# Expert stages of a vision tower: the gate*up product kept in PSUM, its cast moved to ScalarE, weight splits placed elsewhere

## What was changed

Gate and up cycle through three PSUM banks (0, 1 and 7). The clipped up and the product are written back into the up half of the bank. ScalarE casts the product from there to bf16, after its copies for the chunk, and VectorE subtracts with the product read from PSUM. ScalarE's silu of chunk q now waits for the product of chunk q-2, and gate and up of chunk q for the split of chunk q-3. GpSimd splits three experts of the second layer in experts 1, piece by piece between the scatters, three during attention (starting when the layer norm ahead of attention has been written, not when its input has), and three in experts 2.

```diff
-SPLIT_ATTN = 7
+SPLIT_SOON = 3
+SPLIT_ATTN = 6
...
+        def hidden_bank(chunks, q, c):
+            return (0, 1, 7)[c if chunks == 3 else q % 3]
...
@@ TensorE
-                    ge(pe, sem(f"silu_done{L}"), q - 1)
-                    ge(pe, sem(f"up_done{L}"), q - 1)
-                    o_ = ps[:, r, 0:2 * CHUNK]
+                    if isinstance(n, int) and q == 2:
+                        pe.wait_ge(sem(f"slots{L}"), 1)
+                    if not isinstance(n, int) or q >= 3:
+                        pe.wait_ge(sem(f"h_split{L}"), q - 2)
+                    o_ = ps[:, hidden_bank(CH, q, c), 0:2 * CHUNK]
...
@@ ScalarE
+                        hidden = ps[:, hidden_bank(CH, q, c)]
                         act.wait_ge(sem(f"gu_mm{L}"), q + 1)
-                        ge(act, sem(f"h_split{L}"), q - 1)
-                        nc.scalar.activation(t.gs[:, r, :], ps[:, r, 0:CHUNK], ACT.Silu).then_inc(sem(f"silu_done{L}"), 1)
+                        if not isinstance(n, int) or q >= 2:
+                            act.wait_ge(sem(f"h_made{L}"), q - 1)
+                        nc.scalar.activation(t.gs[:, r, :], hidden[:, 0:CHUNK], ACT.Silu).then_inc(sem(f"silu_done{L}"), 1)
                         if c == 0 and not (isinstance(n, int) and n == lay.tiles - 1):
                             turned_x(n + 1, 1 - par)
                         if not isinstance(n, int) or q >= 2:
                             turned_h(q - 2, r)
+                        act.wait_ge(sem(f"h_made{L}"), q + 1)
+                        if not isinstance(n, int) or q >= 2:
+                            act.wait_ge(sem(f"th_mm{L}"), q - 1)
+                        nc.scalar.activation(t.hb[:, r, 0, :], hidden[:, CHUNK:2 * CHUNK],
+                                             ACT.Copy).then_inc(sem(f"h_high{L}"), 1)
...
@@ GpSimd
+            for part in range(2):
+                split(1, 0, [part])
             for n in range(L0.tiles):
                 place(0, n, n % 2)
+                if n + 2 < 4 * SPLIT_SOON:
+                    if (n + 2) % 4 >= 2:
+                        ge(pool, sem("placed0_0"), 16 * (n // 2 + 1))
+                        ge(pool, sem("placed0_1"), 16 * ((n + 1) // 2))
+                    split(1, (n + 2) // 4, [(n + 2) % 4])
...
-            pool.wait_ge(sem("h_new"), 3 * NT)
-            for e in range(SPLIT_ATTN):
+            pool.wait_ge(sem("ln_xn"), 3 * NT)
+            for e in range(SPLIT_SOON, SPLIT_ATTN):
                 split(1, e)
...
@@ VectorE
-                        up_ps = ps[:, r, CHUNK:2 * CHUNK]
+                        up_ps = ps[:, hidden_bank(CH, q, c), CHUNK:2 * CHUNK]
                         dve.wait_ge(sem(f"silu_done{L}"), q + 1)
                         if L == 1:
-                            V.tensor_scalar(t.up[:, r, :], up_ps, LIMIT, -LIMIT, ALU.min,
+                            V.tensor_scalar(up_ps, up_ps, LIMIT, -LIMIT, ALU.min,
                                             ALU.max).then_inc(sem(f"up_done{L}"), 1)
                             dve.wait_ge(sem(f"up_done{L}"), q + 1)
                         if L == 1:
 
-                            V.scalar_tensor_tensor(t.hf[:, r, :], t.gs[:, r, :], SILU_LIMIT, t.up[:, r, :], ALU.min,
+                            V.scalar_tensor_tensor(up_ps, t.gs[:, r, :], SILU_LIMIT, up_ps, ALU.min,
                                                    ALU.mult).then_inc(sem(f"h_made{L}"), 1)
-                            dve.wait_ge(sem(f"h_made{L}"), q + 1)
                         else:
-                            V.tensor_tensor(t.hf[:, r, :], up_ps, t.gs[:, r, :], ALU.mult).then_inc(sem(f"up_done{L}"), 1)
-                            dve.wait_ge(sem(f"up_done{L}"), q + 1)
-                        ge(dve, sem(f"th_mm{L}"), q - 1)
-                        V.tensor_copy(t.hb[:, r, 0, :], t.hf[:, r, :]).then_inc(sem(f"h_high{L}"), 1)
+                            V.tensor_tensor(up_ps, up_ps, t.gs[:, r, :], ALU.mult).then_inc(sem(f"h_made{L}"), 1)
                         dve.wait_ge(sem(f"h_high{L}"), q + 1)
-                        V.tensor_tensor(t.hb[:, r, 1, :], t.hf[:, r, :], t.hb[:, r, 0, :],
+                        V.tensor_tensor(t.hb[:, r, 1, :], up_ps, t.hb[:, r, 0, :],
                                         ALU.subtract).then_inc(sem(f"h_split{L}"), 1)
```

More of the change, by code:

```diff
@@ L296, in sweep @@
             lay = LAYERS[L]
+            if L == 0:
+                for n in range(lay.tiles):
+                    step(n, n % 2)
+                return
             start = lay.start
@@ L590, in gate_up @@
                 def gate_up(n, par, c, e):
-                    q, r = CH * n + c, (CH * par + c) % 2
+                    q = CH * n + c
                     if c == 0:
                         ge(pe, sem(f"xT_done{L}"), n + 1)
-                    ge(pe, sem(f"silu_done{L}"), q - 1)
-                    ge(pe, sem(f"up_done{L}"), q - 1)
-                    o_ = ps[:, r, 0:2 * CHUNK]
+                    if isinstance(n, int) and q == 2:
[3 more added lines that the diff above has]
+                    o_ = ps[:, hidden_bank(CH, q, c), 0:2 * CHUNK]
                     for k, (xk, part) in enumerate(split):
@@ L678, in step @@
                             down(q - 3, (CH * par + c + 1) % 2, n - back, (par + back) % 2, (c - 3) % CH, recent[back])
[L680 to L684, removed]
+                sweep(pe, L, step)
                 Q = CH * lay.tiles
```

## The program it belongs to

```python
# first expert layer, each expert on its tokens
oe = jax.nn.silu(xe @ w1[e]) * (xe @ w2[e]) @ w3[e]
# second expert layer
def _expert(xf, W1, W2, W3):
    gate = jnp.minimum(xf @ W1, LIMIT)
    up = jnp.clip(xf @ W3, -LIMIT, LIMIT)
    return jax.nn.silu(gate) * up @ W2
```

## Where the time went without the edit

| what | value |
|---|---|
| time, median of 3 | 575.59 us (572.89 to 582.08) |
| span of the profiled execution | 575.9 us; granted clock of TensorE 0.858 of full speed on average |
| busy over the span | TensorE 420.0, VectorE 434.8, ScalarE 207.1, GpSimd 257.9 us |
| window 450 to 500 us (experts 2) | TensorE 43.99, VectorE 45.01, ScalarE 21.75 us busy of 50; clock 0.90 |
| window 500 to 550 us (experts 2) | TensorE 45.75, VectorE 41.80, ScalarE 24.68 us busy of 50; clock 1.00 |
| window 275 to 300 us (experts 1) | TensorE 24.54, VectorE 18.83, ScalarE 14.10 us busy of 25; clock 1.00 |
| window 332 to 400 us (attention) | TensorE 60.39, VectorE 44.76, GpSimd 55.28 us busy of 68; clock 0.94 |

### Its profile

How to read it: one execution, slowest core, us unless ns; L and a number is a source line. 1 busy time by engine, 2 the same in 40 slices (tenths; PEclk the granted TensorE clock), 3 DMA queues, 4 the chain that set the end, 5 groups by cost and what they waited for, 6 DMA issues and landing times. The chain is left out here.

```text
span 575.9 us, 8231 instructions
## 1 busy us (share of the span) xinstructions
PE 420.0 (73%) x2477; PEld 278.9 (48%) x2506; DVE 434.8 (76%) x836; ACT 207.1 (36%) x467; POOL 257.9 (45%) x183
## 2 busy tenths in 40 slices
PE   0847767667768655429992698898988699999880
PEld 0735544444445433415661574345955365666550
DVE  0287689999999996607773935877799998888882
ACT  1522357334523300115652151232344154455440
POOL 0079903544445569171223799936057801111120
PEclk9977796877878887559997689989699599999996
DMA  8985630000000001534111575461373221111003
GB/s 213 295 301 164 251 99 1 1 0 0 2 0 0 2 0 55 216 91 166 57 40 57 149 265 185 160 231 39 102 288 102 72 59 55 32 39 41 24 15 106
DMA packets 26945, 57.18 MB, mean 99 GB/s; under 512 B 4592, under 2 KB 15888, under 8 KB 26640
## 3 DMA queue, kind: packets, MB, share of 16 engines
q1 hardware_dynamic: 16208, 42.07, 22.0%
q10 hardware_dynamic: 8400, 9.89, 6.4%
q0 software_dynamic: 2304, 4.80, 2.6%
HBM read 50.10 MB, written 10.42 MB: 105 GB/s over the span
## 5 line engine op out<-in xcount | busy, mean ns | idle before, releaser
L398 PE MATMUL ps<-big 128*128 (+7 forms) x1333 | 259.5, 334 | 66.3 <-DVE big L1252 17.5
L398 PEld LDWEIGHTS ps<-big 128*128 128x128 bf16 (+3 forms) x1361 | 140.6, 114 | 139.9 <-issue 55.8
L1098 POOL TENSOR_TENSOR big<-big 128x1152 f32<-128x1152 f32 x23 | 60.4, 2625 | 80.6 <-DVE big L1232 78.1
L1043 POOL TENSOR_TENSOR big<-big 128x1536 bf16<-128x1536 f32 (+3 forms) x34 | 74.8, 2200 | 47.0 <-DMA big<-in_ex 40.7
L1079 POOL DMA_INDIRECT by_token<-big,tag_to x28 | 28.1, 1003 | 131.2 <-DVE big L1309 88.2
L1232 DVE TENSOR_TENSOR_SCAN big<-big 128x1152 f32<-128x1152 f32 x24 | 85.5, 3564 | 0.0
L398 PE MATMUL ps<-big,ident 128*128 128x288 f32 x192 | 71.2, 530 | 18.8 <-POOL big L1098 14.0
L937 ACT ACTIVATE big<-ps 128x256 f32<-128x256 f32 x87 | 33.4, 384 | 97.3 <-PE ps L398 76.4
L398 PEld LDWEIGHTS ps<-big,ident 128*128 128x128 f32 x192 | 47.0, 256 | 37.8 <-POOL big L1098 18.3
L871 ACT ACTIVATE big<-big,negA 128x280 f32<-128x280 f32 x96 | 42.8, 517 | 56.0 <-DVE big L1232 56.0
L914 ACT ACTIVATE big<-ps 128x512 bf16<-128x512 bf16 x87 | 51.8, 596 | 4.8 <-PE ps L609 4.8
(11 more groups left out here) (154 smaller groups left out, 442.7 us busy)
## 6 DMA issues: line engine op xcount, KB each, us to landing
big<-in_ex SPq DMA_DIRECT2D x9, 768.0 KB, 4.9
land<-in_ex SPq DMA_DIRECT2D x18, 384.0 KB, 3.1
big<-in_ex SPq DMA_DIRECT2D x9, 576.0 KB, 6.5
big<-in_ex SPq DMA_DIRECT2D x8, 512.0 KB, 8.0
land<-in_ex SPq DMA_DIRECT2D x16, 256.0 KB, 2.7
big<-sorted ACTq DMA_DIRECT2D x31, 129.0 KB, 2.1
big<-in_ex SPq DMA_DIRECT2D x8, 384.0 KB, 8.1
sorted<-in_blank SPq DMA_DIRECT2D x1, 2709.0 KB, 10.4
```

The costliest lines, as they stand in the source:

```text
L398: return nc.tensor.matmul(o_, l, r, start=start, stop=stop)
L1043: link(PV.tensor_tensor(wpair[L][:, e, lo:hi, 0], wf32[L][:, e, lo:hi], wpair[L][:, e, lo:hi, 1], ALU.subtract))
L1098: PV.tensor_tensor(w, w, Cb[:, q * QUAD:(q + 1) * QUAD, :], ALU.mult).then_inc(sem("prod_done"), 1)
```

## Expected

VectorE was taken to set the pace of experts 2, TensorE close behind. Experts 2 even, experts 1 +6 us, layer norm and attention about -4 us: +2 us, about 578 us, between 560 and 594 us.

## Timing with the edit

Change in run time: +1.2%.

The changed kernel takes 582.77 us (median of 20 runs, 578.98 to 586.17) against 575.74 us before (20 runs): a ratio of 1.0123, 95% interval 1.0097 to 1.0150. It is slower by 1.2%, the same by the bound of 2%. The profiled execution has a span of 582.3 us at a granted clock of 0.867 (before 575.9 us and 0.858).

The account below looks back on a forecast made before the run.

Parts of the forecast that it names:

- +0.5 us a tile, since ScalarE's cast comes behind its copies: Experts 1: ScalarE gets close to the pace and VectorE waits for its cast; +6 us over 12 tiles.
- comes out even: Experts 2: a longer chain, +6 us and +3 us, against 9 us won back from GpSimd's hold-up.
- 9 of its 13 us: Experts 2: excess of casts and subtractions beside GpSimd, 0.25 us 54 times; with the product in PSUM 9 us should go.
- 0.1 us a chunk: Experts 2: ScalarE's cast takes 0.38 us against VectorE's 0.29 us, lengthening the undisturbed chain; +6 us over 63 chunks.
- 3 us more where a queue start stands behind the cast: Experts 2: +3 us where a queue start or the next silu stands behind ScalarE's cast.
- VectorE sets the pace: Experts 2: VectorE's operations run back to back and fill a tile of 5.76 us, with TensorE close behind.
- -4 us: Layer norm and attention: fewer splits beside them give back about 4 us.
- The way to the slow side: Silu, cast, queue start, product, subtraction in series: tiles 6.7 us (experts 2), 4.6 us (experts 1); slower by over 2%: 0.26.

Follow-up runs that it names:

- PSUM part alone: The changed kernel with all of GpSimd's program as in the kernel before, leaving product in PSUM, cast on ScalarE and three banks: 566.14 us, ratio 0.9815.

## Looking back

### Why the prediction came out right, with the wrong terms

The prediction was 578 us and no change by 2%; measured were 582.8 us, 1.2% slower. The sum was right by luck: errors of both signs cancelled.

The main cause of the measured slowdown is the splitting of three experts' weights between the scatters of experts 1. With that alone undone (seven experts are then split from the attention layer's norm on, two in experts 2) the kernel takes 562.1 us, 2.9% below the kernel before by the ratio of 0.971. First to last scatter of experts 1 takes 43.2 us before, 64.0 us after, and 43.4 us with the early splits undone.

- **Experts 1, "+0.5 us a tile, since ScalarE's cast comes behind its copies": this step failed.** The 6 us were put on the wrong thing and were too few. VectorE does wait 11.5 us for the casts there, but with the cast on ScalarE and no early splits the stretch did not grow (43.4 us, and 42.2 us where the splits ahead of attention also start as before). The tiles are paced by another loop: a scatter is issued, lands some 2.3 us later, and only then does VectorE copy the tags and evict the next tile, which the next scatter needs. Before, VectorE waited for a landing in seven of ten tiles, 7.4 us in all. The prediction counted engines' busy times in a tile and left this loop out, so it gave no price at all to splits put inside it.
- **The early splits cost 20.7 us there, in two parts.** With the same GpSimd pieces but no weight loads in that stage, 54.9 us remained: about 9 us come from the loads that each freed landing buffer sets off, behind which a scatter landed 6.7 us after its issue, and about 11.6 us from the pieces. Of these, 9.4 us are seen on VectorE: tag copies and evictions, SBUF to SBUF, held up by GpSimd (14.3 against 4.9 us). The loads cost some 3 us more in the next stretch, where the last scatter lands 5.63 instead of 2.31 us after its issue.
- **Experts 2, "comes out even": the hold-up was read rightly, the chain was priced too high.** The excess of casts and subtractions was put down to GpSimd, and 9 of its 13 us were expected to go. With the product in PSUM and all splits as before, the first fourteen chunks, where both splits run, took 27.5 instead of 39.25 us, 11.7 us less. The chain through ScalarE was put at 0.1 us a chunk, +6 us in all, and 3 us more where a queue start stands behind the cast. It did cost 0.10 us a chunk in the first ten chunks, but nothing in eighteen chunks of the routed tiles (37.32 us before, 37.23 after). "VectorE sets the pace" fails there: tiles of 5.8 and 6.7 us alternate before, 6.22 us in the mean and not the 5.76 us that the prediction took, and they are as long after, with VectorE 5.6 us less busy. TensorE is busy for 34.7 of the 37 us in both; that it sets the pace was not tried. In all the stage gained 7.9 us, and about 9 us in the kernel with the PSUM part alone, which took 566.1 us, 1.9% less than before. With the splits moved and the product left in SBUF the kernel took 599.8 us.
- **Norm and attention, "-4 us": right sign, too small.** They gave 10.1 us. The largest known part is not fewer splits but their later start: six writes of the norm take 1.80 instead of 9.33 us, of which the later landing of the last scatter takes back 3.3 us. About 3 us of the attention stretch differ between two kernels with the same program there (87.3 and 84.2 us, granted clock 0.90 and 0.93), so a part of its 6.8 us stays unexplained.
- **The way to the slow side, 594 us by a chain in series in each chunk**, did not come: without splits beside it the chain of experts 2 is at most 0.10 us a chunk longer, and the routed tiles take 6.2 us.

### What to carry to other kernels

Work moved into the shadow of a stage is free only if it touches neither the loop that paces the stage nor what that loop waits for: look for the round trip (here scatter, landing, tag copy, eviction), not only for the busiest engine. Ask also what stands behind it on the engine that does it (here scatters behind the third split of experts 2, 2.3 us), and what it frees, because a freed buffer starts the next load, here in front of the small transfers that set the pace. Where a helper engine must run beside VectorE, give VectorE an operand in PSUM, or start the helper after the short SBUF-only operations on the critical path.

### What the runs showed of the hardware

- GpSimd's tensor operations held up VectorE operations of SBUF alone, up to their whole length: a cast of 0.29 us took 2.87, a copy of two columns 1.04 instead of 0.17, a norm's write 1.6 us in the mean (9.33 us for six) instead of 0.3. Not all: a cast of one column, 0.01 us after the start of such an operation (281.96 us, kernel after), took its usual 0.14 us. Subtractions with one operand in PSUM and one in SBUF stayed at 0.42 to 0.43 us beside the same splits.
- A round trip VectorE, ScalarE, VectorE took 0.45 us in experts 2, from the end of the product to the start of the subtraction, of which the cast takes 0.38 us. In experts 1, where the cast can stand behind ScalarE's other work, it was 0.61 us in the mean (11.5 us for 19) and 0.82 us at most.
- A scatter issued 0.5 us after 1.3 MB of expert weights began to load landed 6.7 us later, where 2.3 us is the median before.
